# Three of eight weight folds placed beside the first front, and the loads of batches 1 to 3 placed behind the second head group

## The edit

The cost `FOLD` of one fold is introduced, and `fold_steps` can yield a range of folds. The list now begins with the front of batch 0 merged with folds 0 to 2, then the loads of head groups 0 and 1; the call `fold_steps(0, 3, 3)` behind them covers an empty range. Folds 3 to 7 and the ternary steps stay merged with the rest of batch 0. SyncE issues the transfers of batches 1 to 3 into `X` after those of head group 1, and no longer in `begin`.

```diff
--- before.py
+++ after.py
@@ -78,7 +78,7 @@
 
 
 FRONT0, FRONT1, VALUES, MAXIMA, EXPS, OUT, POWERS = 18800, 23900, 6800, 10400, 19500, 8000, 22500
-LN_COST, START_COST = 4000, 8000
+LN_COST, START_COST, FOLD = 4000, 8000, 6000
 
 
 def merged(*streams):
@@ -222,9 +222,6 @@
 
 
 def opening_steps():
-    yield from front_steps(0, 0)
-    yield ("load", 0), 0
-    yield ("load", 1), 0
     yield from merged((maxima_steps(0), MAXIMA, 0.3, 1.0), (values_steps(0, 0), VALUES, 0.0, 1.0))
     yield from merged((exponentials_steps(0), EXPS, 0.0, 1.0), (maxima_steps(1), MAXIMA, 0.0, 0.85))
 
@@ -242,13 +239,14 @@
         yield from values_steps(1, b + 1)
 
 
-def fold_steps(l):
-    yield ("fold_begin", l), 0
-    for c in range(2):
-        yield ("ctxT", l, c), 0
-    yield ("pause",), 1000
+def fold_steps(l, first=0, end=None):
     last = XHEADS[l] * DH // P
-    for j in range(last):
+    if first == 0:
+        yield ("fold_begin", l), 0
+        for c in range(2):
+            yield ("ctxT", l, c), 0
+        yield ("pause",), 1000
+    for j in range(first, end or last):
         for which in range(2):
             yield ("fold_kv", l, j, which), 0
         for c in range(CC):
@@ -374,10 +372,10 @@
     round0 = FRONT0 + VALUES + NG * (EXPS + MAXIMA) + OUT
     last0 = FRONT1 + VALUES + (NG - 1) * EXPS + (NG - 2) * MAXIMA + OUT
     round1 = FRONT1 + VALUES + NG * POWERS
-    opening = FRONT0 + VALUES + EXPS + 2 * MAXIMA
+    opening = VALUES + EXPS + 2 * MAXIMA
     cross0, cross1, weights0, weights1, weights_fp4, ffn0, ffn1 = 78000, 48000, 58000, 25000, 43800, 47000, 94000
     phases = [(chained(opening_steps(), first_layer_steps(0)), opening + round0,
-               chained(fold_steps(0), ternary_steps()), weights0)]
+               chained(fold_steps(0, 3), ternary_steps()), weights0 - 3 * FOLD)]
     for b in range(1, BATCH):
         phases.append((first_layer_steps(b), round0 if b < BATCH - 1 else last0,
                        after_attention_steps(0, b - 1), cross0 + ffn0))
@@ -387,7 +385,8 @@
     for b in range(1, BATCH):
         phases.append((second_layer_steps(b), round1 if b < BATCH - 1 else NG * POWERS,
                        after_attention_steps(1, b - 1), cross1 + ffn1))
-    order = []
+    order = [step for step, _ in merged((front_steps(0, 0), FRONT0, 0.0, 1.0), (fold_steps(0, 0, 3), 3 * FOLD, 0.0, 1.0))]
+    order += [("load", 0), ("load", 1)] + [step for step, _ in fold_steps(0, 3, 3)]
     for attention, cost_a, other, cost_b in phases:
         order += [step for step, _ in merged((attention, cost_a, 0.0, 1.0), (other, cost_b, 0.0, 1.0))]
     order += [step for step, _ in after_attention_steps(1, BATCH - 1)]
@@ -2098,9 +2097,6 @@
                             ).then_inc(attn_w_here, 16)
                 e.dma_start(proj_w[:, :, :], w["L0_attn_w_proj"].rearrange("(c p) o -> p c o", p=P)
                             ).then_inc(proj_w_here, 16)
-                for b in range(1, BATCH):
-                    load_x(b)
-
             def cut(l, b, q):
                 side, j, half = q // 4, q // 2 % 2, q % 2
                 toks = slice(half * HALF, (half + 1) * HALF)
@@ -2142,6 +2138,10 @@
                                 ).then_inc(SK_here[i], 16)
                     e.dma_start(SK[i][L1_ROWS + 3:L1_ROWS + 6, :, :], gate_dram[b][0:3, hs, :]).then_inc(SK_here[i], 16)
 
+                if n == 1:
+                    for other in range(1, BATCH):
+                        load_x(other)
+
             def load_attn_w():
                 go.wait_ge(*full("values", 0, BATCH - 1, NT - 2))
                 e.dma_start(attn_w[:, :, :], w["L1_attn_W"].rearrange("(c p) o -> p c o", p=P)).then_inc(attn_w_here, 16)
```

## What the kernel has to compute

```python
x = x + _L0_attn_ref(_layernorm(x), w_attn, w_proj)
x = x + _L0_xattn_ref(_layernorm(x), ctx_768, Wq, Wk, Wv, Wo, bo)
x = x + _L0_ffn_ref(_layernorm(x), w_gate, w_up, w_down)
...
# _L0_xattn_ref, the part that the folds serve
q, k, v = heads(x @ Wq), heads(context @ Wk), heads(context @ Wv)
attn = softmax(q @ k^T * scale)
out = (attn @ v) @ Wo + bo
```

## The kernel as it stood

| | |
|---|---|
| time, median of 3 (lowest, highest) | 2924.71 us (2922.68, 2928.16) |
| the profiled execution's own time | 2932.81 us |
| its span | 2931.5 us |
| TensorE busy in matmuls | 2352.7 us, 80% |
| VectorE busy | 1935.4 us, 66% |
| ScalarE busy | 1441.2 us, 49% |
| GpSimd busy | 737.3 us, 25% |
| mean granted TensorE clock | 0.897 |

### Its profile

The page is one execution under the profiler, slowest core; times in us unless marked ns, Lnnn a source line. Parts: engine busy times, 40 slices in busy tenths (PEclk is TensorE's granted clock), DMA queues, the critical chain, the costliest instruction groups (busy, mean ns, idle before and its releaser), DMA issues. The chain is left out here.

```text
span 2931.5 us, 42556 instructions
## 1 busy us (share of the span) xinstructions
PE 2352.7 (80%) x15457; PEld 1369.7 (47%) x15518; DVE 1935.4 (66%) x4962; ACT 1441.2 (49%) x3177; POOL 737.3 (25%) x1088
## 2 busy tenths in 40 slices
PE   4897879877798777688879877887987698879767
PEld 2443435534455433344445444544555355546545
DVE  2754577677476788666856578666755676577567
ACT  2455434434434343344555566645854566657411
POOL 0010012100022002220024332444434344446323
PEclk8898889979899897899889889888999899989889
DMA  6344321112402112311211221121121221220000
GB/s 170 71 114 95 91 82 34 35 45 49 134 22 46 46 22 61 88 31 45 47 37 35 51 51 27 40 63 35 32 50 36 62 45 40 44 54 8 27 30 15
DMA packets 95374, 154.69 MB, mean 53 GB/s; under 512 B 12062, under 2 KB 79782, under 8 KB 88542
## 3 DMA queue, kind: packets, MB, share of 16 engines
q1 hardware_dynamic: 87358, 120.85, 18.2%
q0 software_dynamic: 7808, 31.13, 3.5%
HBM read 102.92 MB, written 49.02 MB: 52 GB/s over the span
## 5 line engine op out<-in xcount | busy, mean ns | idle before, releaser
L1740 ACT ACTIVATE prob<-bank 128x512 f32<-128x512 f32 (+3 forms) x768 | 344.3, 499 | 356.2 <-PE bank L853 179.8
L1779 ACT ACTIVATE prob<-prob 128x512 f32<-128x512 f32 (+3 forms) x768 | 369.2, 525 | 111.0 <-DVE prob L1346 109.4
L1291 DVE CUSTOM_DVE_ANT_0 bank<-bank,mask_qk 128x128 f32<-128x128 f32 (+3 forms) x512 | 245.4, 505 | 153.3 <-PE bank L834 152.3
L1985 POOL TENSOR_TENSOR prob<-prob,Y 128x128 f32<-128x128 f32 x512 | 241.6, 493 | 260.0 <-ACT prob L1779 258.5
L834 PE MATMUL bank<-SK,SQ 102*128 102x512 bf16 (+3 forms) x768 | 228.0, 358 | 89.7 <-issue 25.4
L850 PE MATMUL bank<-SQ,SK 105*128 105x512 bf16 (+3 forms) x768 | 245.3, 353 | 51.6 <-DMA SQ<-max_dram 13.2
L1038 PE MATMUL bank<-arena 128*128 128x385 f32 (+2 forms) x640 | 252.6, 522 | 31.0 <-DMA arena<-VO_dram 25.9
L1066 PE MATMUL bank<-arena 128*128 128x256 f32 (+1 forms) x960 | 258.1, 396 | 2.9 <-ACT arena L1867 2.9
L1346 DVE TENSOR_SCALAR prob<-bank 128x512 int32<-128x512 int32 (+3 forms) x384 | 201.7, 548 | 59.8 <-PE bank L918 58.5
L918 PE MATMUL bank<-SQ,SK 96*128 96x512 bf16 (+3 forms) x768 | 205.3, 345 | 40.6 <-DVE prob L1346 34.9
L1674 ACT ACTIVATE arena<-bank 128x256 f32<-128x256 f32 (+5 forms) x260 | 132.5, 513 | 186.6 <-PE bank L773 62.4
(11 more groups left out here) (206 smaller groups left out, 4508.2 us busy)
## 6 DMA issues: line engine op xcount, KB each, us to landing
qk_dram<-qk_parts SPq DMA_DIRECT2D x128, 192.0 KB, 2.8
SQ<-qk_dram SPq DMA_DIRECT2D x32, 384.0 KB
SK<-qk_dram SPq DMA_DIRECT2D x32, 384.0 KB
SQ<-qk_dram SPq DMA_DIRECT2D x32, 256.0 KB
SK<-qk_dram SPq DMA_DIRECT2D x32, 256.0 KB
A_dram<-arena SPq DMA_DIRECT2D x48, 154.0 KB
VO_dram<-arena SPq DMA_DIRECT2D x48, 154.0 KB
arena<-fp_gu_dram POOLq DMA_DIRECT2D x4, 1408.0 KB, 6.5
```

The source lines that it names most:

```text
L1291: masked = e.tensor_tensor_reduce(bank[:, 0:width], bank[:, 0:width], mask_qk[:, HALF - width:HALF], 1.0, NEG, ALU.add, ALU.max, to)
L1740: e.activation(prob[number % NPROB][:, 0:width], bank[:, 0:width], ACT.Exp).then_inc(scalar_emptied, 1)
L1779: e.activation(pr, pr, ACT.Square, bias=EPS_POW / 2, scale=0.5).then_inc(squared, 1)
L1985: e.tensor_tensor(pr[:, 0:P], pr[:, 0:P], decays[h][:, k * P:(k + 1) * P], ALU.mult).then_inc(diag_decayed, 1)
```

## A guess before measuring

TensorE and its waits, for the context transfer and the first read back, were taken to bound the opening. First maximum some 8 us later, less 16 us given back in batch 0: -8 us, so 2916.5 us, range 2906 to 2929.

## Timing with the edit

Run time stayed within half a per cent, down by 0.39%.

| | before | after |
|---|---|---|
| median of 7 runs (lowest, highest) | 2924.71 us (2921.12, 2936.07) | 2913.25 us (2910.78, 2923.9) |
| ratio to before, 95% interval | | 0.9961 (0.9945 to 0.9976) |
| the profiled execution's span | 2931.5 us | 2916.1 us |
| mean granted TensorE clock of it | 0.897 | 0.899 |

A forecast was written before the change was run, and what follows sets the result against it.

The forecast's parts named there:

- likeliest case: Whole kernel: chances 0.58 faster by over 0.2%, 0.32 within that, 0.10 slower.
- The early start: Opening: the context lands earlier, so TensorE starts at about 12.8 us instead of 20.8; all 8 us count.
- the size of the moved work: Ahead of the second standstill: three folds instead of about 0.85, so about 21 us more TensorE work.
- the standstill ahead of the first row maximum: TensorE's 23.5 us wait for the first head group's read back: the cuts' tail inside it shrinks by perhaps 5 us.
- the account of how the moved folds are paid back: Rest of batch 0: the 21 us are missing there, three quarters count as given back, minus 16 us.
- The rival: Front queue: folds' 24 stores cost 4 us, only a quarter comes back; +7 us, 2932 us; chance of slower 0.10.

## Afterwards

### Why the prediction was right

The time, 2913.25 us, lies 3.3 us below the predicted 2916.5, and faster was the likeliest case. The early start and the size of the moved work were right; the standstill ahead of the first row maximum and the account of how the moved folds are paid back were not. That the total fits is in part luck: the prediction had the first maximum 8 us late and 16 us given back afterwards; measured, it came 2.1 us late and 14.4 were given back by the stored maxima of head group 6, most of them at a place it had not looked at.

**The main cause.** The change makes the kernel 11.5 us faster (ratio 0.9961, 0.9945 to 0.9976) because the context transfer, which TensorE waits for at the start, no longer queues behind the transfers of batches 1 to 3: TensorE began at 11.4 us and not at 20.8. With those three transfers moved alone, and not one fold, the kernel took 2916.3 us, ratio 0.9964 (0.9949 to 0.9979). With the three folds moved alone it took 2921.98 us, ratio 0.9993 (0.9977 to 1.0009), no difference that can be told from none. The moved folds do not leave the stages alone: by themselves they delay the first row maximum by 11.6 us, but that is paid back later, so that little is left of either.

**The start.** The prediction said that TensorE would begin at about 12.8 us, 8 us earlier, and that all of this would count. It began at 11.4 us, 9.4 earlier; with the transfers moved alone the first maximum came 9.2 us earlier and the lead was still 10.1 us at 500 us.

**The folds ahead of the first maximum.** It counted 21 us more of TensorE work there, from 0.85 of a fold before to three at 10 us each; the matmuls of the folds rose from 10.8 to 31.7 us, so 20.9. The way there was a little off: the beginning of a fourth fold stands there too and a fold took about 9 us. (The units of cost add up to 219,100 and not to the 213,600 of the prediction, which makes the 0.85 a 0.83 and changes nothing.) It took 5 us for what the standstill behind them, until the first head group is read back, would shrink; the standstill fell from 23.5 to 14.6 us, 8.9. This term was mis-sized: the first maximum came at 79.0 us, not 85. With the folds moved alone it came 11.6 us later than before, not the 16 that 21 less 5 would give.

**The giving back, the step that failed.** The prediction had three quarters of those 21 us given back through the rest of batch 0, because TensorE is 93% busy there. With the folds moved alone, the kernel's lag went from 11.6 to only 7.6 us over the 236 us up to the stored row maxima of head group 4, the first of batch 1. TensorE's busy time in that stretch fell by 12.1 us (210.0 to 198.0) and the stretch by 4.0, so most of what was taken out left holes. Then, between the stored maxima of head groups 4 and 5, the lag of 7.6 turned into a lead of 6.2 us. The prediction did not look at that place: the end of the folds, where batch 0 meets batch 1. SyncE issues in list order, so the last fold's stores, whose data come late, held up the read back of the next head group, and the ternary weights, which take the folds' memory, came later still: VectorE waited 13.1 us for them. The change ends the folds earlier in the list as a side effect. With the later folds spread out so that the last one ends as late as before, and everything else of the change in place, VectorE waited 11.8 us again, the stretch took 87.0 us and not 69.6, and the time was 2927.34 us, ratio 1.0002 (0.9988 to 1.0016): the gain was gone. (Spread out like this, 7.4 us did come back by group 4: how much TensorE gives back depends on where the folds are thinned out.) In the kernel before, reading that head group back ahead of the stores shortened the stretch from 83.8 to 73.5 us and the time by 0.34% (ratio 0.9966, 0.995 to 0.9983). Sums over other data, without the wait for the weights (the ternary scales left out), shortened it to 76.8 us; both together to 73.0. So of the 14.3 us by which the change shortened the stretch, about 7 are VectorE's wait for the weights and about 4 the late read back, by one profile of each kernel and counted in this order; the last 3 to 4 are as much as the four last steps of that fold need on TensorE (4.1 us), which is argued from their durations and not shown by a run.

**The rival.** The prediction's way to a slower kernel was that the moved folds' stores delay the cuts and the read back at the front. Its mechanism, the folds' stores in the one queue that everything else uses, was the right one at the wrong end. Beside the front ScalarE waited 3.8 us for these stores, and the first maximum still came 6 us earlier than predicted; at the far end the stores of the last fold had been costing some 10 us of the stretch in the kernel before, and the change took them out of the way.

**What stays open.** Between the stored maxima of groups 5 and 6 each kernel with three folds beside the front took 109.2 to 109.6 us, the one before 106.2. That is 3 us lost again. The moved folds are not needed for it: the kernel before, with the early read back and with the ternary sums and roundings spread out, took 110.7 us there. In that kernel, in the one after and in the one with the folds moved alone, TensorE waits some 8 us for a layer norm of VectorE in this stretch; with the folds spread out that wait is 1.4 us and the stretch as long. No run tells why.

### What to carry to other kernels

Work that is moved ahead of a fixed wait need not be paid back where its engine is busy later: look in the trace for the place where its stream ends, and for what waits behind it there. An engine that issues transfers in program order makes an early read wait for a late store that merely stands ahead of it, so put a read that is needed soon ahead of stores whose data come late. Loads that nothing needs for hundreds of microseconds belong behind the first small one that something does.

### What the runs showed of the hardware

- An issue is not always cheap. The issue of the context transfer took 2.88 us behind the three transfers of 1 MB, and 0.47 us ahead of them; put behind the read back of group 1, the three together took 16.27 us of SyncE. The row of the kernel before, and then two of the kernel after:

```profile
9.85 2.88 SPq L2158 DMA_DIRECT2D arena<-in_ctx  x1
```

```profile
3.34 0.47 SPq L2158 DMA_DIRECT2D arena<-in_ctx  x1
...
71.53 16.27 SPq L2089 DMA_DIRECT2D X<-in_x  x3
```

  The Trainium skill, "DMA: Bandwidth & Descriptors", section "Issuing engines are not separate DMA queues", says that issuing from several engines saves only the sequencer's time, "which is usually small relative to the DMA itself". For the context the trace agrees only in part: its issue was 0.47 of about 8 us from there to TensorE's start when little was queued ahead, but 2.88 of 11.0 us behind the three large transfers. The 10.3 us of the stretch between groups 4 and 5 are no issue time: they are what SyncE's order was worth, with a read listed behind stores whose data were late.

- The stretch where batch 0 meets batch 1 also differs in the clock. The windows of before (stretch, length, busy us of the engines, granted clock, DMA share, GB/s):

```profile
330.00:344.00 14.00, 9.70 (x78) 5.86 (x76) 0.69 (x1) 7.01 (x19) 0.00 (x0) 0.96 0.78 144
344.00:358.00 14.00, 9.62 (x36) 5.09 (x34) 7.44 (x13) 1.79 (x3) 0.00 (x0) 0.62 0.64 227
358.00:372.00 14.00, 11.44 (x36) 5.80 (x35) 13.82 (x32) 4.52 (x8) 0.00 (x0) 0.56 0.07 31
```

  and of after:

```profile
321.60:335.00 13.40, 11.01 (x58) 9.13 (x59) 5.07 (x4) 5.82 (x11) 0.00 (x0) 1.00 0.71 127
335.00:349.00 14.00, 12.49 (x94) 6.45 (x92) 11.17 (x28) 6.73 (x18) 0.00 (x0) 1.00 0.10 39
349.00:363.00 14.00, 9.49 (x30) 5.50 (x31) 10.47 (x25) 3.50 (x7) 0.00 (x0) 0.63 0.09 37
```

  Before, the granted clock fell from 0.96 to 0.62 and 0.56, most of the time the lower level of 1.2 GHz, after TensorE had stood still for 3.0 us until 343.8 us; in the kernel after it stayed at the upper level, 2.4 GHz, until 349 us. From 340 to 344 us of the kernel before TensorE was busy for 1.0 us of 4.0; in the kernel after it was busy for 0.6 us of 3.0 from 349 to 352 us, and the clock was 0.50 in the 4 us behind that. Eight matmuls of one form (`bank<-proj_w,xnT`) took 1.99 us at 334.7 us of the kernel before and 3.45 us at 346.9. TensorE's busy time there is therefore partly slow matmuls and not only more work. The Trainium skill, "TensorE: Matmul & The Clock Gate", section "Part 1: The HAM clock gate (the "warmup" mystery)", says that an idle TensorE is throttled to the lower level and that activity releases it; the trace agrees, with 0.96 before the standstill and 0.62 behind it.
